# One layer norm in place of two in the routing phase, with copies moved between engines

**Profile.** The page is one execution under the profiler, slowest core; times in us unless marked ns, Lnnn a source line. Parts: engine busy times, 40 slices in busy tenths (PEclk is TensorE's granted clock), DMA queues, the critical chain, the costliest instruction groups (busy, mean ns, idle before and its releaser), DMA issues.

```text
span 1104.5 us, 22433 instructions
## 1 busy us (share of the span) xinstructions
PE 1005.7 (91%) x7440; PEld 671.8 (61%) x7440; DVE 805.8 (73%) x1427; ACT 602.5 (55%) x1084; POOL 429.7 (39%) x493
## 2 busy tenths in 40 slices
PE   5688899999986788878999999999999999999996
PEld 3466777777753444545666666656666666666664
DVE  5546677777766788857778788787787787877754
ACT  2367687787853888864353444443544534444421
POOL 5258776767765434328313132042131230420000
PEclk8889999999998999999999999999999999999999
DMA  7957786877741544454335235153343352452122
GB/s 213 192 122 141 158 155 161 155 161 144 159 106 50 171 113 100 124 129 150 77 93 149 49 79 169 30 154 93 80 129 92 82 161 39 106 141 45 29 68 80
DMA packets 122162, 128.38 MB, mean 116 GB/s; under 512 B 49556, under 2 KB 110472, under 8 KB 122072
## 3 DMA queue, kind: packets, MB, share of 16 engines
q1 hardware_dynamic: 108016, 85.51, 35.6%
q0 software_dynamic: 10896, 40.61, 12.3%
q10 hardware_dynamic: 3160, 1.11, 0.6%
HBM read 80.22 MB, written 29.96 MB: 100 GB/s over the span
## 4 chain that ended last, share of the span: by engine, by line
PE 52%; DVE 1%; issue 1%; ACT 1%; DVEq 0%; ACTq 0%
PE down L1883 15%; PE second L1324 15%; PE up L1324 7%; PE gate L1324 7%; PE mix L1829 5%; PE mix L1822 3%; DVE hid_l L1718 0%; DVE x L1689 0%; PE mix L1819 0%; ACT hid_h L1800 0%; DVE gate_sb L1706 0%; ACT wgu_h L1382 0%; DVE wd_l L1726 0%; ACT gate_sb L1783 0%; ACT slot_h L1769 0%
## 5 line engine op out<-in xcount | busy, mean ns | idle before, releaser
L426 POOL TENSOR_TENSOR p_l<-p_f,p_h 121x800 f16<-121x800 f32 (+1 forms) x96 | 163.5, 1718 | 78.8 <-ACT p_h L712 77.9
L535 DVE TENSOR_REDUCE head_max<-at_rows 100x2 f32<-100x722 f32 x124 | 112.9, 910 | 68.9 <-PE at_rows L790 67.1
L1800 ACT ACTIVATE hid_h<-gate_sb,hid_scale 128x512 f16<-128x512 f32 x128 | 91.9, 718 | 99.7 <-DVE gate_sb L1706 99.6
L1883 PE MATMUL down<-wd_h,hid_h 128*128 128x256 f16 x512 | 140.2, 274 | 5.2 <-DVE hid_l L1718 4.9
L1883 PE MATMUL down<-wd_h,hid_l 128*128 128x256 f16 x512 | 140.4, 274 | 0.0
L1883 PE MATMUL down<-wd_l,hid_h 128*128 128x256 f16 x512 | 140.2, 274 | 0.0
L1783 ACT ACTIVATE gate_sb<-gate,bgu,un_gate 128x512 f32<-128x512 f32 x63 | 48.8, 775 | 150.9 <-PE gate L1324 150.9
L1718 DVE SCALAR_TENSOR_TENSOR hid_l<-gate_sb,hid_scale,hid_h 128x512 f16<-128x512 f32 x128 | 101.0, 789 | 19.7 <-ACT hid_h L1800 16.4
L707 ACT ACTIVATE p_f<-at_cols 121x800 f32<-121x800 f32 (+1 forms) x96 | 79.6, 829 | 25.9 <-PE at_cols L812 24.7
L1370 POOL DMA_DIRECT2D bd<-in_bd x16 | 9.0, 563 | 212.4 <-DVE eo L1740 212.4
L712 ACT ACTIVATE p_h<-p_f 121x800 f16<-121x800 f32 (+1 forms) x96 | 83.6, 871 | 3.0
(11 more groups left out here) (218 smaller groups left out, 2525.1 us busy)
## 6 DMA issues: line engine op xcount, KB each, us to landing
eo_pair<-eo SPq DMA_DIRECT2D x128, 128.0 KB, 2.6
k_parts<-kq_n SPq DMA_DIRECT2D x16, 724.0 KB, 3.6
kt<-k_parts SPq DMA_DIRECT2D x32, 362.0 KB
wgu<-in_Wg POOLq DMA_DIRECT2D x16, 512.0 KB, 5.4
wgu<-in_Wu POOLq DMA_DIRECT2D x16, 512.0 KB, 6.8
wd<-in_Wd POOLq DMA_DIRECT2D x16, 512.0 KB, 5.3
combine<-combT SPq DMA_DIRECT2D x16, 400.0 KB, 4.4
dispatch<-dispT SPq DMA_DIRECT2D x16, 400.0 KB
```

The source lines that it names most:

```text
L426: nc.gpsimd.tensor_tensor(p_l[i][0:kn, :, 0:N], p_f[i][0:kn], p_h[i][0:kn, :, 0:N], ALU.subtract).then_inc(p_low, 1)
L535: nc.vector.tensor_reduce(head_max[:, :, r], bank[0:N, :, 0:S], AX.X, ALU.max).then_inc(max_ready, 1)
L1800: nc.scalar.activation(hid_h[:, c, :], gate[c % 2][:], ACT.Copy, scale=keep["hid_scale"][:, bass.ds(ex, 1)]).then_inc(hidh_ready, 1)
L1883: mm = nc.tensor.matmul(down_ps[t // 2][:, t % 2, :], ht[:, c, t * P:(t + 1) * P], wt[:, c, :], start=(c == 0 and k == 0), stop=(c == FC - ...
```

**Timings so far.**

| | us |
|---|---|
| median of 3 runs (lowest to highest) | 1110.19 (1107.48 to 1111.70) |
| span of the profiled execution | 1104.5 |
| attention, to the first routing instruction | 352.8 |
| routing, first statistics to the last dispatch store issued | 352.8 to 488.7 |
| busy in the span: TensorE, VectorE, ScalarE, GpSimd | 1005.7, 805.8, 602.5, 429.7 |
| one pass of a norm on VectorE, 100x256 (lines 1106, 1114, 1116, 1121) | 0.41 to 0.43 |
| one statistics and one aggregate (lines 1108, 1111) | 0.43, 0.18 |
| waits of VectorE for GpSimd's powers in a step (lines 1106, 1114) | 0.25, 0.54 |
| copy of one half of the combine transposes, token copy (ScalarE, lines 1164, 1180) | 0.50, 0.41 |

**Task.**

```python
x = x + xattn(layernorm(x), ctx, ctx, mask, wq, ..., bo)      # x: 16 x 100 x 256, ctx: 16 x 361 x 256
x = x + ffn(layernorm(x), norm_g, norm_b, ...)

def layernorm(x):                      # no gain, no bias
    return (x - mean(x)) / sqrt(var(x) + 1e-5)

def ffn(x, norm_g, norm_b, slot_g, slot_b, scale, slot_embeds, Wg, bg, Wu, bu, Wd, bd):
    x = (x - mean(x)) * rsqrt(var(x) + 1e-5) * norm_g + norm_b        # the second norm in a row
    se = (layernorm(slot_embeds) * slot_g + slot_b) * scale           # 16 experts x 64 slots
    logits = einsum("bnd,esd->bnes", x, se)
    dispatch = softmax(logits, axis=1)                                # over the 100 tokens
    combine = softmax(logits.reshape(b, n, -1), axis=-1)              # over the 1024 slots
    slots = einsum("bnd,bnes->besd", x, dispatch)
    gate = gelu(einsum("besd,edf->besf", slots, Wg) + bg)
    up = einsum("besd,edf->besf", slots, Wu) + bu
    eout = einsum("besf,efo->beso", gate * up, Wd) + bd
    return einsum("bns,bso->bno", combine, eout)
```

**Modification.** The second norm works on (x - m) / sqrt(v + eps), whose mean is 0 and whose variance is v / (v + eps), so both together are (x - m) / sqrt(v (1 + eps) + eps * eps). The change makes one set of statistics, one power, and two passes on VectorE: `centre`, (x - m) * gain, and `tokens`, that times the power plus the bias. The `tokens` pass stands in slot 5, behind the two dispatch evictions. The copy of the tokens into `xn` goes from ScalarE to GpSimd, and the second half of the combine transposes is copied by VectorE in slot 1. The norm of batch 0 at the end of attention is merged in the same manner.

```diff
-    "ln1": 0, "ln2": 3, "ln3": 4,
+    "moments": 0, "centre": 3, "tokens": 5,
...
-                    dve.wait_ge(rn["l1_rs"], 1)
-                    nc.vector.tensor_scalar(rn["y"][:], x1_all[:, 0, :], rn["mv"][:, 0:1], rn["rs"][:], ALU.subtract, ALU.mult).then_inc(rn["l1_ready"], 1)
-                    dve.wait_ge(rn["l1_ready"], 1)
-                    nc.vector.bn_stats(rn["st2"][:], rn["y"][:]).then_inc(rn["l2_mv"], 1)
-                    dve.wait_ge(rn["l2_mv"], 1)
-                    nc.vector.bn_aggr(rn["mv2"][:], rn["st2"][:]).then_inc(rn["l2_mv"], 1)
+                    dve.wait_ge(norm_step, 12)
+                    nc.vector.scalar_tensor_tensor(rn["y"][:], x1_all[:, 0, :], rn["mv"][:, 0:1], keep["norm_g"][0:N, :],
+                                                   ALU.subtract, ALU.mult).then_inc(rn["centred"], 1)
...
-                dve.wait_ge(norm_step, 12)
-                dve.wait_ge(rn["l2_rs"], 1)
-                nc.vector.tensor_scalar(rn["y"][:], rn["y"][:], rn["mv2"][:, 0:1], rn["rs2"][:], ALU.subtract, ALU.mult).then_inc(rn["l2_n"], 1)
-                dve.wait_ge(rn["l2_n"], 1)
-                nc.vector.tensor_tensor(rn["y"][:], rn["y"][:], keep["norm_g"][0:N, :], ALU.mult).then_inc(rn["l2_g"], 1)
-                dve.wait_ge(rn["l2_g"], 1)
-                nc.vector.tensor_tensor(rn["nx"][:], rn["y"][:], keep["norm_b"][0:N, :], ALU.add).then_inc(rn["l2_ready"], 1)
+                dve.wait_ge(rn["centred"], 1)
+                dve.wait_ge(rn["rs_ready"], 1)
+                nc.vector.scalar_tensor_tensor(rn["nx"][:], rn["y"][:], rn["rs"][:], keep["norm_b"][0:N, :], ALU.mult, ALU.add).then_inc(rn["xn_ready"], 1)
 
...
-                sp.wait_ge(combT_ready, 2 * b)
+                for g in range(2):
+                    sp.wait_ge(combT_ready[g], b)
...
-                pool.wait_ge(l1_mv, 2 * p + 2)
+                both_norms_rstd(nc, pool, rn, p, t >= -1)
+            if logit:
+                pool.wait_ge(xn_ready, b + 2)
                 pool.sem_inc(waited, 1)
-                nc.gpsimd.tensor_scalar(ve[:], mv[:, 1:2], LN_EPS, None, ALU.add).then_inc(l1_ve, 1)
-                pool.wait_ge(l1_ve, p + 1)
-                if t >= -1:
-                    pool.wait_ge(l1_ready, p)
-                nc.gpsimd.tensor_tensor(rs[:], ve[:], neg_half[0:N, :], ALU.pow).then_inc(l1_rs, 1)
-                pool.wait_ge(l2_mv, 2 * p + 2)
-                pool.sem_inc(waited, 1)
-                nc.gpsimd.tensor_scalar(ve2[:], mv2[:, 1:2], LN_EPS, None, ALU.add).then_inc(l2_ve, 1)
-                pool.wait_ge(l2_ve, p + 1)
-                if t >= -1:
-                    pool.wait_ge(l2_n, p)
-                nc.gpsimd.tensor_tensor(rs2[:], ve2[:], neg_half[0:N, :], ALU.pow).then_inc(l2_rs, 1)
-
+                nc.gpsimd.tensor_copy(at_mid(xn_all, b + 1), xn[:]).then_inc(xn_kept, 1)
...
+            if weights and s == AT_RT["combT_out"][1]:
+                dve.wait_ge(combT_done, 2 * (b - 1) + 2)
+                if t >= 2:
+                    dve.wait_ge(comb_stored, 16 * (b - 1))
+                nc.vector.tensor_copy(combT[:, SG:SC, :], out_ps[:, 1, 0:SG * N].rearrange("p (j n) -> p j n", j=SG)).then_inc(combT_ready[1], 1)
...
-            if norm and s == AT_RT["ln1"]:
-                nc.vector.bn_stats(st[:], at_mid(x1_all, p)).then_inc(l1_mv, 1)
-                dve.wait_ge(l1_mv, 2 * p + 1)
+            if norm and s == AT_RT["moments"]:
+                moments(nc, dve, rn, at_mid(x1_all, p), p)
+            if norm and s == AT_RT["centre"]:
+                dve.wait_ge(mv_ready, 2 * p + 2)
+                if t >= -1:
+                    dve.wait_ge(xn_ready, p)
                 dve.sem_inc(waited, 1)
-                nc.vector.bn_aggr(mv[:], st[:]).then_inc(l1_mv, 1)
-            if norm and s == AT_RT["ln2"]:
-                dve.wait_ge(l1_rs, p + 1)
-                nc.vector.tensor_scalar(y[:], at_mid(x1_all, p), mv[:, 0:1], rs[:], ALU.subtract, ALU.mult).then_inc(l1_ready, 1)
-                dve.wait_ge(l1_ready, p + 1)
-                nc.vector.bn_stats(st2[:], y[:]).then_inc(l2_mv, 1)
-                dve.wait_ge(l2_mv, 2 * p + 1)
-                dve.sem_inc(waited, 1)
-                nc.vector.bn_aggr(mv2[:], st2[:]).then_inc(l2_mv, 1)
-            if norm and s == AT_RT["ln3"]:
-                dve.wait_ge(l2_rs, p + 1)
-                nc.vector.tensor_scalar(y[:], y[:], mv2[:, 0:1], rs2[:], ALU.subtract, ALU.mult).then_inc(l2_n, 1)
-                dve.wait_ge(l2_n, p + 1)
-                nc.vector.tensor_tensor(y[:], y[:], norm_g[0:N, :], ALU.mult).then_inc(l2_g, 1)
-                dve.wait_ge(l2_g, p + 1)
+                nc.vector.scalar_tensor_tensor(y[:], at_mid(x1_all, p), rn["mv"][:, 0:1], norm_g[0:N, :], ALU.subtract, ALU.mult).then_inc(centred, 1)
+            if norm and s == AT_RT["tokens"]:
+                dve.wait_ge(centred, p + 1)
+                dve.wait_ge(rs_ready, p + 1)
                 if t >= -1:
                     dve.wait_ge(xnT_done, p)
                     dve.wait_ge(xn_kept, p)
-                nc.vector.tensor_tensor(xn[:], y[:], norm_b[0:N, :], ALU.add).then_inc(xn_ready, 1)
+                nc.vector.scalar_tensor_tensor(xn[:], y[:], rn["rs"][:], norm_b[0:N, :], ALU.mult, ALU.add).then_inc(xn_ready, 1)
...
-                if weights and s == AT_RT["combT_out"][g]:
+                if weights and g == 0 and s == AT_RT["combT_out"][g]:
...
-                act.wait_ge(xn_ready, n + 1)
-                act.sem_inc(waited, 1)
-                nc.scalar.activation(at_mid(xn_all, n), xn[:], ACT.Copy).then_inc(xn_kept, 1)
...
-                    pe.wait_ge(combT_ready, 2 * (b - 1) + g + 1)
+                    pe.wait_ge(combT_ready[g], b)
...
+def both_norms_rstd(nc, pool, rn, n, free):
+    pool.wait_ge(rn["mv_ready"], 2 * n + 2)
+    pool.sem_inc(rn["waited"], 1)
+    nc.gpsimd.tensor_scalar(rn["ve"][:], rn["mv"][:, 1:2], 1.0 + LN_EPS, LN_EPS * LN_EPS, ALU.mult, ALU.add).then_inc(rn["ve_ready"], 1)
+    pool.wait_ge(rn["ve_ready"], n + 1)
+    if free:
+        pool.wait_ge(rn["xn_ready"], n)
+    nc.gpsimd.tensor_tensor(rn["rs"][:], rn["ve"][:], rn["neg_half"][0:N, :], ALU.pow).then_inc(rn["rs_ready"], 1)
+def moments(nc, dve, rn, x1, n):
+    nc.vector.bn_stats(rn["st"][:], x1).then_inc(rn["mv_ready"], 1)
+    dve.wait_ge(rn["mv_ready"], 2 * n + 1)
+    dve.sem_inc(rn["waited"], 1)
+    nc.vector.bn_aggr(rn["mv"][:], rn["st"][:]).then_inc(rn["mv_ready"], 1)
```

More of the change, by code:

```diff
@@ L410, in step @@
             for i in range(NHALF + 1):
[L411 to L415, removed]
                 if keys and i == POOL_AT["norm"]:
@@ L444, in step @@
             if t == B - 2:
[L445 to L448, removed]
+                both_norms_rstd(nc, pool, rn, 0, False)
         steps(pool, step)
@@ L647, in step @@
                 dve.wait_ge(x1_ready, 1)
-                nc.vector.bn_stats(rn["st"][:], x1_all[:, 0, :]).then_inc(rn["l1_mv"], 1)
-                dve.wait_ge(rn["l1_mv"], 1)
-                nc.vector.bn_aggr(rn["mv"][:], rn["st"][:]).then_inc(rn["l1_mv"], 1)
+                moments(nc, dve, rn, x1_all[:, 0, :], 0)
                 norm_scaled()
             if t == B - 1:
-                dve.wait_ge(norm_step, 12)
-                dve.wait_ge(rn["l2_rs"], 1)
-                nc.vector.tensor_scalar(rn["y"][:], rn["y"][:], rn["mv2"][:, 0:1], rn["rs2"][:], ALU.subtract, ALU.mult).then_inc(rn["l2_n"], 1)
-                dve.wait_ge(rn["l2_n"], 1)
-                nc.vector.tensor_tensor(rn["y"][:], rn["y"][:], keep["norm_g"][0:N, :], ALU.mult).then_inc(rn["l2_g"], 1)
-                dve.wait_ge(rn["l2_g"], 1)
-                nc.vector.tensor_tensor(rn["nx"][:], rn["y"][:], keep["norm_b"][0:N, :], ALU.add).then_inc(rn["l2_ready"], 1)
+                dve.wait_ge(rn["centred"], 1)
+                dve.wait_ge(rn["rs_ready"], 1)
+                nc.vector.scalar_tensor_tensor(rn["nx"][:], rn["y"][:], rn["rs"][:], keep["norm_b"][0:N, :], ALU.mult, ALU.add).then_inc(rn["xn_ready"], 1)
         mask_parts()
@@ L971, in routing_phase @@
     rn = keep["norm"]
-    st, mv, ve, rs, st2, mv2, ve2, rs2, y, xn = (rn[n] for n in ("st", "mv", "ve", "rs", "st2", "mv2", "ve2", "rs2", "y", "nx"))
+    y, xn = rn["y"], rn["nx"]
     xnT = sb("rt_xnT", [P, 2, N], F32)
@@ L978, in routing_phase @@
     combT, dispT = keep["combT"], keep["dispT"]
-    l1_mv, l1_ve, l1_rs, l1_ready = (rn["l1_" + n] for n in ("mv", "ve", "rs", "ready"))
-    l2_mv, l2_ve, l2_rs, l2_n, l2_g, xn_ready = (rn["l2_" + n] for n in ("mv", "ve", "rs", "n", "g", "ready"))
+    mv_ready, rs_ready, centred, xn_ready = (rn[n] for n in ("mv_ready", "rs_ready", "centred", "xn_ready"))
     xn_kept, xnT_done, xnT_ready, logits_done = sem("xn_kept"), sem("xnT_done"), sem("xnT_ready"), sem("logits_done")
@@ L985, in routing_phase @@
         sem(n) for n in ("lT_done", "slotmax_ready", "edisp_ready", "rzs_ready", "dispn_ready"))
```

(11 more changed lines are left out.)

**After the run.** Faster: a run takes 0.8% less time than it did.

The changed kernel takes 1100.38 us (median of 15 runs, 1094.41 to 1106.86) against 1108.31 us for the kernel before (15 runs, 1104.09 to 1115.89); the ratio is 0.992 with a 95% interval of 0.9904 to 0.9937, a gain of 7 to 10.6 us. Predicted were 1105 us, in a range from 1100.5, so the time lies just under the range.

The account below looks back on a forecast made before the run. VectorE was taken to bound routing before, a two-step chain through all engines after. About 0.38 us a step gave 4.5 us over twelve steps, plus 0.8 at the end of attention: 1110.2 less 5.3 is 1105 us, range 1100.5 to 1109.5.

Parts of the forecast that it names:

- VectorE bounds a routing step: Routing between batches, before the change: VectorE's work sets the 7.59 us step, with little idle time, 0.8 us of it waits.
- After the merge a chain through all engines binds: Routing after the change: a loop through all engines spanning two steps, 14.25 us, sets 7.1 to 7.25 us a step.
- The moved copies are neither bound nor gain: Routing: VectorE gains a 0.55 us copy, ScalarE loses copies of 0.50 and 0.41 us; neither engine then binds.
- The end of attention gives 0.8 us: End of attention: two VectorE passes of 0.42 us fewer stand before the last weighted sums, saving 0.8 us.
- The way to a slower kernel: Routing: combine store issued about 1 us later, next copy waits, slot maxima slip; 0.4 us lost in twelve steps, 1115 us.
- The sum: Whole kernel: twelve routing steps gain 4.5 us, end of attention 0.8; 1110.2 less 5.3 gives 1105 us.
- The start of routing: First routing steps: they wait for logits, so the change gains nothing there.
- The expert phase is unchanged: Experts after routing: the phase begins earlier by the whole sum and is itself unchanged.

**Why the prediction fell short of the gain.**

The time fell by 7.9 us, from 1108.31 to 1100.38; forecast were 5.3 us less than 1110.2. The main cause is that VectorE has less to do in a step of routing. Before, its own work was the length of a step, 7.59 us. Merging the norms took from it one set of statistics, two passes and both waits for GpSimd's powers, and the step fell to 7.23 us. With the norms merged and both copies left on ScalarE two steps took 14.57 us, beside 14.46 with the copies moved and 15.18 before, so in the step the merge is the cause. With the changed routing alone, and the end of attention as it was, the kernel took 1101.7 us against 1108.8; with the merged norm at the end of attention alone 1107.8, which cannot be told from before. In time the cause is shown only in part. With the norms merged and no copy moved the kernel took 1103.63 us (ratio 0.9973, between 0.9954 and 0.9992), 3 us less than before by the ratio and 4.6 by the medians. With the copies alone moved it took as long as before. What the copies add to the merge is open.

The steps of the prediction:

- **VectorE bounds a routing step.** Right. With the two copies alone moved, one of them on to VectorE and off ScalarE, a step at TensorE's higher clock level grew from 7.59 to 7.77 us, and the time stayed the same (ratio 1.0). Its own work in the changed kernel, put at 5.8 us a step, is 5.6: two steps of 14.46 us less 3.30 of waiting for TensorE.
- **After the merge a chain through all engines binds, over two steps, 7.1 to 7.25 us a step.** Right, at 7.23. With the last norm pass put ahead of the dispatch eviction, which takes one pass of 0.39 us off the chain, two steps took 14.06 us instead of 14.46. The steps of 6.75 and 7.71 us by turns fit a loop closed over two steps, and the links of the changed kernel add up to its 14.46 us. The prediction's links added up to 14.25: the logit copy, up to the logit transposes, was put at 1.19 us and is 1.28 (the copy itself took 1.13 before), logit transposes to logits at 1.45 and is 1.50, the statistics ahead of the maximum at 0.75 and are 0.82. Half of 14.25 is 7.13, a gain of 0.47 us a step. The forecast took 0.38, within its range, and 0.36 was measured: that this term came out so well is in part luck. The Trainium skill (Perfetto Trace Analysis, section Optimization Strategy) tells the reader to find the gaps of the engine in question and what instruction ends them; here such a search, repeated until it came back to its own start, gave the new step to 1.5%.
- **The moved copies are neither bound nor gain.** Right for the steps: with both copies left on ScalarE two steps took 14.57 us. Not shown for the time: that kernel was 3.2 us slower than the changed one, the intervals of their ratios (0.9954 to 0.9992 and 0.9904 to 0.9937) do not meet, and routing explains 1.3 of it.
- **The end of attention gives 0.8 us.** The passes gave 0.86: one of 0.39 us stands there instead of 1.25 us of them. The timed runs, at a ratio of 0.9995 with this alone, do not resolve it.
- **The way to a slower kernel: the combine store is issued later, and the next copy waits for it, 0.4 us lost in each step.** It did not come so. In the six steps from 394 to 438 us ScalarE's copy waited for the store once, for 0.95 us, in a step of 7.81 us where its like took 7.71.
- **The sum: 4.5 us in twelve steps, 0.8 ahead of them, nothing else, from 1110.2.** This step failed, in its base and in the size of the gain. The base was the median of three runs, 1110.19, where 15 runs give 1108.31. Routing and the end of attention measured 4.7 and 0.86, together 5.6 us, near the 5.3 of the sum. But the time fell by 7.9 us (by 7 to 10.6 from the ratio), so that 2 to 3 us of the measured gain are not in the terms that were summed: of the 4.6 us between 1105 and 1100.38, 1.9 are the base and 2.7 are gain that was not forecast. That routing came so near is in part luck. Eleven steps gave 4.1 us. The two around a fall of the granted clock near 385 us (0.80 in the second of them before, 0.83 after) gave nothing, 15.98 and 16.14 us. The start of routing, put at nothing, gave 0.7, of which 0.4 is its first logits (5.83 and 5.47 us, where the others take 3.68).
- **The expert phase is unchanged.** Its instructions are; its time was not in the profiled pair, 613.9 and 611.4 us. 1.6 us of that is one fall of the granted clock in the execution of before. That execution was the odd one: in the profiles of the changed kernel and of five others, two of them with the old norm in routing, the experts took 609.7 to 611.7 us. So the 2.5 us of the pair are no effect of the change.

What the other 2 to 3 us are is not settled. The two profiles do not hold them: they differ by 5.9 us. The timed runs are 1.7 to 2.2 us longer than their spans, so the profiled execution of before, with a span of 1104.5, stands for about 1106.3 us, an estimate and 2 us below that kernel's median, while that of the changed kernel is its median run. A candidate is how long TensorE stands at its lower clock level: over its 15 runs the changed kernel's mean granted clock was 0.9777, over 37 runs of the kernel before, in the comparisons of the experiments, 0.9748. That is 49 and 56 us at the lower level (twice what is missing from 1, times the span). Among those 37 runs the time rises by 0.25 us for each us at the lower level, which makes the difference worth 1.7 us, an estimate. By the same slope the kernel with the norms merged and no copy moved (0.9754, 54 us) would be 1.3 of its 3.2 us slower for this reason. Against the clock speaks that the kernel with the changed routing alone had 0.9748 in its six runs, as before, and was still 7.1 us faster. Whether the shorter step keeps the clock up or the runs drew better was not tried.

**What to carry to other kernels.**

When an engine that sets the step is relieved, follow the next loop before summing the relief: here 2.4 us less work, partly given back by a copy of 0.55, shortened the step by 0.36, since TensorE cannot go on before the eviction, the tokens and the logit copy have gone round. Then look where the relieved engine now stands idle, and put into that gap whatever still stands behind it on the loop: one pass moved from slot 5 to slot 4 took another 0.2 us off each step, though its time of 1100.0 us cannot be told from the changed kernel's. And give the range room for what no term holds: two terms that were each right to 0.2 us, one of them partly by luck, still left a median 4.6 us off, 1.9 of it because the base was a median of three runs that scatter by 4 us. A step's length in a profile is to be read with the clock beside it: with the copies alone moved, steps of 7.77 and 8.44 us differed by the clock and not by the change.

**What the hardware showed that was not expected.**

TensorE's granted clock can fall for one short stretch in one execution and not in another, with the same instructions and the same idle time before it: 0.73 over a stretch of 6.4 us in the experts of before, 1.00 over the same work after. The logits of one batch take 3.68 us at the higher level and 5.37 where the clock fell. With the copies alone moved, two of the steps of routing had such a fall and took 8.44 us instead of 7.77. A single profiled pair differed by 2.5 us in a stage that the change doesn't touch, 1.6 of it by such a fall.

GpSimd copies 100x256 f32 in 0.40 us, as fast as ScalarE (0.41). Where that copy runs beside VectorE's centring pass, which reads two operands, the pass is longer. The pass with the copy on GpSimd (count: shortest/median/longest ns):

```profile
L1085 DVE SCALAR_TENSOR_TENSOR rt_y<-x,rt_mv,norm_g x15: 475/490/525, 355.0 to 462.9; 100x256 f32<-100x256 f32 x15
```

And with the copy on ScalarE, in the kernel with the merge alone:

```profile
L1075 DVE SCALAR_TENSOR_TENSOR rt_y<-x,rt_mv,norm_g x15: 473/476/485, 357.5 to 466.4; 100x256 f32<-100x256 f32 x15
```

The pass was 0.52 or 0.53 us long (start to start 0.44 or 0.45 instead of 0.39) in the seven steps in which the copy had 0.24 us or more to run when the pass began, and 0.48 or 0.49 in the three in which it had 0.15 to 0.22. One of the seven:

```profile
410.81 0.40 POOL L1024 COPY xn<-rt_nx 100x256 f32 x1
410.96 0.52 DVE L1085 SCALAR_TENSOR_TENSOR rt_y<-x,rt_mv,norm_g 100x256 f32<-100x256 f32 x1
```

It is 0.05 us in a slot with time to spare. The Trainium skill (SBUF — State Buffer, section Who interferes with whom) says that a VectorE instruction with two SBUF inputs contends with a GpSimd instruction that reads SBUF, and calls the contention for the port pair that the two engines share an exclusive lock. The contention is there in the trace. That the copy shut the pass out until it had ended is not: it had 0.25 us to run when the pass began (410.96 to 411.21), and the pass lost 0.05, as far as spans on GpSimd can be trusted.
